# Sixteen-head attention in two layers: value products in two groups of eight heads a turn instead of four of four, with the FFN product and VectorE's statistics moved

### Which function is being tuned?

```python
def _L0_attn_a_ref(x, Wq, bq, Wk, bk, Wv, bv, Wo, bo):   # 16 heads of 8
    q = _rope(proj(Wq, bq))
    k = _rope(proj(Wk, bk))
    v = proj(Wv, bv)
    scores = jnp.einsum('bhtd,bhsd->bhts', q, k) / scale      # scale = sqrt(8)
    attn = jax.nn.softmax(scores, axis=-1)
    out = jnp.einsum('bhts,bhsd->bhtd', attn, v)
    out = out.transpose(0, 2, 1, 3).reshape(Bb, Tt, C)
    return jnp.einsum('btc,oc->bto', out, Wo) + bo
# _L0_attn_b_ref: the same without rope, each projection scaled: einsum(x, w) * s + b
def _L0_ffn_ref(hidden_states, W, b, lora_down, lora_up, down_aux, up_aux):
    lilora_weight = up_aux @ (lora_up @ (lora_down @ down_aux))
    base = jnp.einsum('bsi,oi->bso', hidden_states, W) + b
    delta = jnp.einsum('bsi,oi->bso', hidden_states, lilora_weight)
    return base + ALPHA * delta
x = x + _L0_attn_a_ref(_layernorm(x), ...)
x = x + _L0_ffn_ref(_layernorm(x), ...)
x = x + _L0_attn_b_ref(_layernorm(x), ...)
x = x + _L0_ffn_ref(_layernorm(x), ...)
return x
```

### Which lines change?

Four numbers of the value products become two: the products over heads 0 to 7 stand together behind the token-major scores of head 10, and those over heads 8 to 15 together behind head 2 of the next turn. Each holds 32 matmuls instead of 16. The FFN product `z` moves from head 9 to head 11. On VectorE the second half of the statistics of `x1` and both statistics of `xa` stand behind the reduction of head 2, the aggregation of `xa` moves from head 6 to 4, the update `x2` from 10 to 12, and the reciprocal from 12 to 13.

```diff
--- before.py
+++ after.py
@@ -36,15 +36,15 @@
 
 
 
-PE_AT = {"x1T": 1, "xnT": 1, "q": 4, "mrow": 5, "k": 8, "z": 9, "y0": 12, "y1": 13, "v": 15}
+PE_AT = {"x1T": 1, "xnT": 1, "q": 4, "mrow": 5, "k": 8, "z": 11, "y0": 12, "y1": 13, "v": 15}
 ACT_AT = {"x1T": 1, "xnT": 2, "o_sb": 3, "mrow": 5, "xn_0": 12, "xn_1": 13, "v": 15}
-DVE_AT = {"st2_1": 1, "aggr2": 3, "st1_0": 4, "st1_1": 5, "aggr1": 6, "x2_0": 10, "x2_1": 10,
-          "recip": 12, "x1": 14, "st2_0": 15}
+DVE_AT = {"st2_1": 2, "st1_0": 2, "st1_1": 2, "aggr2": 3, "aggr1": 4, "x2_0": 12, "x2_1": 12,
+          "recip": 13, "x1": 14, "st2_0": 15}
 
 QK_OUT_AT = [{(0, 0): 4, (0, 1): 6, (0, 2): 7, (1, 0): 8, (1, 1): 9, (1, 2): 10},
              {(0, 0): 4, (0, 1): 6, (1, 0): 8, (1, 1): 10}]
 
-QUADS_AT = {0: 6, 1: 10, 2: 14, 3: 18}
+OCTETS_AT = {0: 10, 1: 18}
 POOL_ORDER = ["x1b", "xb", "mxp", "splits", "norm", "rstd", "rope"]
 POOL_LAST = ["x1b", "xb", "rstd", "norm"]
 SP_ORDER = ["stacks", "sums", "parts", "rows", "reciprocals"]
@@ -792,10 +792,11 @@
                             small_product(n, name, pieces)
                     if n.has(2):
                         token_major_scores(n, h)
-                    for u, at in QUADS_AT.items():
+                    for r, at in OCTETS_AT.items():
 
                         if h == at % H and n.has(-(at // H)):
-                            times_v(n, -(at // H), u)
+                            for i in range(2):
+                                times_v(n, -(at // H), 2 * r + i)
             steps(pe, step)
 
 
```

### What does the profiler show before the change?

One profiled execution on the slowest core, in us unless ns is written; L12 is line 12 of the kernel. 1 busy time (PEld: TensorE's weight loads), 2 busy tenths in 40 slices (PEclk: granted clock), 3 DMA queues, 4 the chain that ended last, 5 costly groups with the idle time before them and its releaser, 6 DMA issues.

```text
span 1055.7 us, 31063 instructions
## 1 busy us (share of the span) xinstructions
PE 1000.6 (95%) x9868; PEld 667.1 (63%) x9868; DVE 815.8 (77%) x1801; ACT 846.9 (80%) x1858; POOL 684.0 (65%) x924
## 2 busy tenths in 40 slices
PE   3499999999999999999999999999999999999994
PEld 2155666666666666666666666666666666666653
DVE  1387788888888888888888888888888888887842
ACT  4259898888888888888888888888888888887682
POOL 6677888888988888886565455545554555455233
PEclk9999999999999999999999999999999999999997
DMA  8554465556455545555654565555555655654411
GB/s 226 158 142 120 131 160 140 148 150 166 143 137 165 143 135 155 153 152 141 169 151 136 155 172 147 143 159 158 148 140 157 170 146 139 158 162 139 108 47 54
DMA packets 153498, 153.70 MB, mean 146 GB/s; under 512 B 34526, under 2 KB 135006, under 8 KB 143838
## 3 DMA queue, kind: packets, MB, share of 16 engines
q1 hardware_dynamic: 153414, 152.64, 52.6%
HBM read 114.85 MB, written 35.65 MB: 143 GB/s over the span
## 4 chain that ended last, share of the span: by engine, by line
PE 86%; DVE 6%; DMA 3%; issue 2%; POOL 1%; ACT 1%; SPq 1%; DVEq 0%; POOLq 0%; ACTq 0%
PE ps_pv L714 24%; PE ps_mx L701 22%; PE ps_st L688 21%; PE ps_small L760 6%; DVE mx L609 5%; PE ps_small L774 3%; PE ps_small L766 3%; PE ps_small L745 3%; PE ps_small L742 2%; PE ps_small L731 2%; PE ps_small L752 1%; DMA pack_rows<-in_pack_rows 1%; DMA k_dram<-part 1%; DMA ks<-k_dram 1%; DVE stat L575 0%
## 5 line engine op out<-in xcount | busy, mean ns | idle before, releaser
L609 DVE TENSOR_REDUCE mx<-ps_mx 128x2 f32<-128x512 f32 x1024 | 687.4, 688 | 187.2 <-PE ps_mx L701 176.3
L493 ACT ACTIVATE pt<-ps_st 128x512 f32<-128x512 f32 x1024 | 593.3, 598 | 142.2 <-PE ps_st L688 136.1
L701 PE MATMUL ps_mx<-ks,qs 100*128 100x256 bf16 x2048 | 400.9, 278 | 23.7 <-DMA ks<-k_dram 14.2
L688 PE MATMUL ps_st<-qs,ks 102*128 102x256 bf16 x2048 | 393.1, 274 | 0.8 <-ACT pt L493 0.7
L714 PE MATMUL ps_pv<-pt,vpad 128*32 128x256 f32 x4096 | 274.1, 385 | 0.8 <-ACT pt L493 0.5
L688 PEld LDWEIGHTS ps_st<-qs,ks 102*128 102x128 bf16 x2048 | 177.5, 97 | 128.3 <-issue 74.9
L701 PEld LDWEIGHTS ps_mx<-ks,qs 100*128 100x128 bf16 x2048 | 186.6, 99 | 100.9 <-DVE mx L609 50.9
L441 POOL TENSOR_TENSOR x1b<-x,pack_rows 128x256 f32<-128x256 f32 x64 | 46.7, 730 | 211.6 <-DVE x L634 174.6
L714 PEld LDWEIGHTS ps_pv<-pt,vpad 128*32 128x32 f32 x4096 | 107.0, 109 | 98.8 <-issue 44.3
L418 POOL TENSOR_TENSOR ctxn<-o_sb,rb 128x512 f32<-128x512 f32 x64 | 81.5, 1274 | 14.5 <-DMA rb<-rsum_dram 14.5
L760 PE MATMUL ps_small<-pack_second,ctxn 128*128 128x128 f32 x512 | 81.2, 282 | 7.4 <-POOL ctxn L418 7.2
(11 more groups left out here) (70 smaller groups left out, 977.7 us busy)
## 6 DMA issues: line engine op xcount, KB each, us to landing
qs<-q_dram SPq DMA_DIRECT2D x64, 576.0 KB
ks<-k_dram SPq DMA_DIRECT2D x192, 192.0 KB
rb<-rsum_dram SPq DMA_DIRECT2D x128, 128.0 KB
q_dram<-part SPq DMA_DIRECT2D x64, 192.0 KB
k_dram<-part SPq DMA_DIRECT2D x192, 64.0 KB
xa<-in_x SPq DMA_DIRECT2D x16, 256.0 KB, 3.0
xr<-in_x SPq DMA_DIRECT2D x16, 256.0 KB, 3.8
mid<-x SPq DMA_DIRECT2D x16, 256.0 KB, 5.7
```

The costliest lines, as they stand in the source:

```text
L493: nc.scalar.activation(pt[:, u, h % 4], ps_st[:, ST_BANK[h]], ACT.Exp, scale=float(D) ** -0.5).then_inc(exp_ok, 1)
L609: nc.vector.tensor_reduce(mx[:, n.ring(2, 2), :, h], ps_mx[:, h % 2], AX, ALU.max, negate=True).then_inc(mx_ok, 1)
L688: last = mm(ps_st[:, ST_BANK[h], s], ks[0:KALL, r, h, s * 128:s * 128 + 128], qs[0:KALL, r, h, :], start=True, stop=True)
L701: last = mm(ps_mx[:, h % 2, i], qs[0:KMAX, r, h, i * 128:i * 128 + 128], ks[0:KMAX, r, h, :], start=True, stop=True)
```

### How fast was the old version?

| what | value |
|---|---|
| median of 3 runs | 1053.47 us |
| profiled execution, its time | 1057.52 us |
| its span in the trace | 1055.7 us |
| granted TensorE clock, mean | 0.995 |
| PE (TensorE products) busy | 1000.6 us, 95% |
| ScalarE (ACT) busy | 846.9 us, 80% |
| VectorE (DVE) busy | 815.8 us, 77% |
| of it the maximum reductions (L609) | 687.4 us, 1024 of 688 ns |
| GpSimd (POOL) busy | 684.0 us, 65% |
| mean share of the 16 DMA engines in the middle turns | 0.51 to 0.55 |

### What did the forecast say?

TensorE and VectorE together were taken to pace the kernel. A turn grows from 15.21 to 16.0 us; 0.75 us over some 62 steady turns is 46 us, giving 1098 us, range 1070 to 1118.

### What happened to the run time?

Change in run time: +4.0%.

The changed kernel took 1097.01 us (median of 4 runs, 1093.86 to 1100.36) beside 1054.24 us for the kernel before (median of 4 runs, one more than in the section on the metric): the ratio is 1.0399, with a 95% interval of 1.0357 to 1.0441. It is 43 us slower.

What follows compares the result with a forecast made beforehand.

Steps and rivals of the forecast that it cites:

- the main mechanism: Token-major scores: VectorE, with only two full buffers, idles under the large groups; TensorE's waits grow from 0.5 to 1.8 us a turn.
- one turn of the kernel before stands for all: Steady turns: one turn of 15.21 us was used, with 0.75 us lost in each of some 62 turns.
- ScalarE comes second throughout: Exponentials of the scores: ScalarE has three buffers and "seems second" in setting the pace; no time was given to it.
- The saving: Value products on TensorE: some 0.23 us of each group is entering and leaving; two groups fewer save 0.46 us a turn.
- VectorE's turn: VectorE's steady turn: about 12.2 us of work, 3.3 idle under the groups and 0.4 to 0.5 in small gaps, 16.0 us.
- The strongest way to the other side: Steady turns: two-buffer lag covers the pauses, waits stay 0.5 us, 0.46 us saved gives 1025 us; faster by over 0.5%: 0.06.

### Why was the prediction right, and where it was not?

**Outcome.** The forecast was slower, 1098 us with a range of 1070 to 1118 us; the measured time is 1097.01 us beside 1054.24 us for the kernel before. The direction and the main mechanism hold. Two steps do not: that one turn of the kernel before stands for all, and that ScalarE comes second throughout. The sum is nearer than its parts, and that is luck.

**Main cause: VectorE cannot bridge the longer pauses.** The forecast said that larger groups leave VectorE idle, since it can hold only two score buffers, and that TensorE then waits for its reductions. The weight loads of the token-major scores waited 116.8 us for reductions after the change and 50.9 us before. In the middle of the run (500 to 800 us) that was 1.7 us a turn against 0.5 us; 1.8 us was forecast. The proof is the length of the reductions. With each reading half of the keys, in 0.42 instead of 0.68 us, the loss fell from 43 to 26 us (1061.3 against 1035.4 us). With the transfer of the row maxima issued first as well, the changed kernel took 1043.6 us and the unchanged one 1039.0 us: 4.6 us are left, or 8.2 us against the unchanged kernel with the old order of transfers (1035.4 us), with the groups as they are. Issuing the maxima first with full reductions did nothing (1097.7 us), so it is the length of the reductions that counts. No run gave the token-major scores a third buffer; the part that the number of buffers plays is read from the timeline, where VectorE finishes the reductions in hand 0.8 us into the first group and then stands idle.

**The saving.** Forecast was 0.23 us for each group merged away, 0.46 us a turn. A group of 32 matmuls held the queue 1.87 us instead of 2 x 1.01 us and spared 0.10 us of entry: 0.50 us a turn.

**VectorE's turn.** Forecast were 2.2 us idle under the first large group and 1.1 us under the second, and a turn of 16.0 us, made of 12.2 us of work and 3.7 to 3.8 us idle. The trace has 2.15 us and about 1.1 us (0.97 to 1.16) in nearly every steady turn, and 12.2 us of work and 3.7 us idle in turns of 15.9 us, with rope and without.

**The first step that was off: one turn stood for all.** The turn of 15.21 us that the forecast used lies at the changeover, in the middle of the run. Turns of the unchanged kernel average 15.47 us in the half with rope and 15.07 us in the other; those of the changed kernel 15.92 and 15.87 us. So the forecast loss of 0.75 us a turn is about right for the second half (0.80 us) and far above what the first half shows (0.44 us). In the 55 steady turns the loss is 34 us where the forecast gives 41 us. That the whole still comes to 43 us (40 us between the two profiled executions), beside a forecast of 46 us, is due to the end of the run, to which the forecast gave no term: from the start of the last transposes to the end the changed kernel took 110.2 us and the unchanged one 101.8 us. Why is not shown; the granted clock averaged 0.79 over the last 49 us after the change and 0.87 over the last 41 us before. The forecast's own terms also add to some 1100 us (1053.5 plus 46), not 1098.

**The second: ScalarE "seems second".** In the half with rope ScalarE sets part of the pace. The unchanged kernel already waited there 0.85 us a turn for exponentials, which fell to 0.4 us when the waits for reductions rose from 0.65 to 1.5 us. That fits the smaller loss in this half: the new waits in part take the place of old ones. And with the grouping alone, the FFN product at its old head 9 waited 0.8 us in each turn of this half for ScalarE to empty its PSUM buffer, where it had waited 0.17 us with small groups, and the turn was 16.05 us. Behind the group, at head 11, it no longer waited. With the large groups and the gathered statistics, moving it and the x2 update saved 0.45 us a turn there and cost 0.53 us in the other half. The forecast counted only a cost.

**What each part costs.** The grouping alone took 1076.8 us (22 us more), the moves of the FFN product and of VectorE's work alone 1066.9 us (12 us more), and both together 43 us. In the second half the FFN product behind the group was worth 0.30 us and the displaced x2 update 0.23 us a turn: the update had fitted into the pause at its old head, and at head 12 it stands among reductions that TensorE waits for. Gathering the statistics under the second group did not help: with the FFN product and the x2 update at their old heads the kernel took 1085.1 us with the statistics gathered and 1076.8 us without, the reciprocal one head later in the first.

**The strongest way to the other side,** that the lag of two buffers covers the pauses and the saved 0.46 us comes through (1025 us), did not happen. Even with shortened reductions and early maxima the saving did not show. The score products then waited 54.5 us for ScalarE's exponentials, against 34.2 us in the unchanged kernel treated the same way, which is the likely reason and was not tested.

### What carries over to other kernels?

Where one engine feeds another through two buffers, count how long the feeder is away at a stretch, not only what it saves by being away less often: a pause longer than the work in two buffers is lost on the fed engine, and it comes back as waits if that engine has little slack between the pauses. Small work of the fed engine that fits into the pause (here the x2 update, 0.23 us a turn) is better there than among the work that the feeder waits for. A product of the feeder's right behind the pause lengthens it (0.30 us a turn here), unless its old place would make it wait for a third engine. Take the length of a repeated stage from each of its phases, here with and without rope, and check the place of every small product against the engine that empties its buffer.

### What did the runs show of the hardware that was not expected?

In the kernel with shortened reductions and large groups, a wait of 1.84 us of TensorE for a transfer was followed by a fall of the granted clock, but not at once. The products after the wait ran at the full clock for 0.9 us (granted clock 1.00 from 697.9 to 698.8). Then it was 0.50, that is 1.2 of the 2.4 GHz, from 698.9 to 702.2, and 1.00 again behind it. Pairs of score products stood 0.43 us apart in it, and the group of value products that it covered for the most part took 2.73 us (700.51 to 703.24) instead of 1.87 us. The Trainium skill, "TensorE: Matmul & The Clock Gate", section "HAM oscillation — how this bites in real kernels", describes matmuls that wait for DMA between bursts and start the next burst at the lower clock. This trace agrees that the fall follows such a wait, here a single one in an otherwise dense stream, and differs in that the next products still started at the full clock. In the full kernel after, waits for row maxima reached 1.2 us, and the granted clock stayed at 1.00 in both stretches of steady turns.

A reduction over 128x256 took 0.42 us where one over 128x512 took 0.68 to 0.69 us, so that half of the elements saved 0.26 us and not half of the time. And making one engine faster was enough to bring an old weakness out: the transfer of the row maxima, for which the score products waited 8.3 us in all with full reductions, cost the shortened kernel after some 18 us (1061.3 against 1043.6 us), until it was issued ahead of the larger ones.
